# A fused graph-attention and expert kernel: norm, routing lists and row gathers rearranged, adjacency loads paced

### Which function is being tuned?

```python
# x: 2048 tokens x 256, adj: 2048 x 2048 of 0/1
n   = layernorm(x)
x   = x + masked_attention(n, adj, 8 heads of 64) @ Wo     # the "gnn"
n   = layernorm(x)
o   = attention(n, 8 heads of 32) @ Wo + bo                # the "ffn" layer
h   = layernorm(n + o) * ln1_g + ln1_b                     # the second norm
p   = softmax(h @ gate_W + gate_b); e = argmax(p); g = max(p)
y   = gelu(h @ W1[e] + b1[e]) @ W2[e] + b2[e]              # 8 experts, one per token
out = x + g * y
```

### What was edited?

Opening: from the fourth adjacency tile on, GpSimd issues a load only when the mask work on the tile three before is done; the filling of the sorted buffer is gone. Second attention: GpSimd computes the first norm of the residual plus the output bias, in place, one tile every eight steps. Tail: VectorE adds the projection in one operation instead of two; the first eight tiles are normalised on ScalarE, the others on VectorE; gain and bias of the norm are applied where the turned tiles leave PSUM; four tiles are turned between projections. Rows stay in token order: each row in HBM holds the residual and the normalised token side by side. Lists of token number and gate per slot come from 16 one-hot matmuls, and one gather per expert tile (six buffers) brings both halves of the row.

```diff
@@ opening, GpSimd
             for t in range(T):
+                if t >= 3:
+                    pool.wait_ge(s_mask, t - 2)
                 pool.dma_start(mask_rows[:, t, :], adj[t * P:(t + 1) * P, :]).then_inc(s_adj[t], 16)
-            pool.wait_ge(s_zero_in, 2)
-            pool.dma_start(sorted_d.rearrange("(j p) d -> p j d", p=P),
-                           unused_rows.unsqueeze(1).to_broadcast([P, SLOTS, ROW])).then_inc(s_zero, 16)
@@ second attention, GpSimd
+            def base_of(t):
...
+                pool.tensor_scalar(xs[:, t, :], xs[:, t, :], mv[:, t, 0:1], rstd[:, t:t + 1], ALU.subtract, ALU.mult)\
+                    .then_inc(s_base, 1)
+                pool.wait_ge(s_base, 2 * t + 1)
+                pool.tensor_tensor(xs[:, t, :], xs[:, t, :], bias_o, ALU.add).then_inc(s_base, 1)
...
+                if s % 8 == 7 and s // 8 < T:
+                    base_of(s // 8)
@@ rows into HBM, SyncE
+            for t in range(0, T, 2):
+                sp.wait_ge(s_normed[t // HALF], t % HALF + 2)
+                sp.dma_start(rows_d[t * P:(t + 2) * P, D:2 * D].rearrange("(t p) d -> p t d", p=P), ts[:, t:t + 2, :])\
+                    .then_inc(s_norm_stored, 16)
@@ second norm, VectorE
             def residual(t):
                 dve.wait_ge(F.s.proj, t + 1)
-                nc.vector.scalar_tensor_tensor(out=ts[:, t, :], in0=xs[:, t, :], scalar=rstd1[:, t:t + 1],
-                                               in1=ps[:, t % 4, 0:D], op0=ALU.mult, op1=ALU.add)\
-                    .then_inc(F.s.proj_used, 1)
+                nc.vector.tensor_tensor(ts[:, t, :], ps[:, t % 4, 0:D], xs[:, t, :], ALU.add).then_inc(F.s.proj_used, 1)
                 dve.wait_ge(F.s.proj_used, t + 1)
-                nc.vector.scalar_tensor_tensor(out=ts[:, t, :], in0=ts[:, t, :], scalar=shift[:, t:t + 1],
-                                               in1=bias_o, op0=ALU.subtract, op1=ALU.add).then_inc(s_hsum, 1)
...
+            norm_factors(s_ln2, s_sqrt2, residual, mv2, 0)
...
+            norm_factors(s_ln2, s_sqrt2, residual, mv2, 1)
+            for t in range(HALF, T):
+                nc.vector.tensor_scalar(ts[:, t, :], ts[:, t, :], mv2[:, t, 0:1], rstd[:, t:t + 1],
+                                        ALU.subtract, ALU.mult).then_inc(s_normed[1], 1)
@@ second norm, ScalarE
+            root(0)
+            act.wait_ge(s_neg_mean, 1)
+            for t in range(HALF):
+                nc.scalar.activation(ts[:, t, :], ts[:, t, :], ACT.Identity, bias=neg_mean[:, t:t + 1],
+                                     scale=rstd[:, t:t + 1]).then_inc(s_normed[0], 1)
...
+            turned_out(0)
+            turned_out(1)
+            root(1)
+            for t in range(2, T):
+                turned_out(t)
@@ turns, TensorE
+            def turned_beside(t):
+                if t == HALF + 3:
+                    pe.wait_ge(F.s.acc_out, 2 * HEADS)
+                if t >= HALF + 3 and t < T - 1:
+                    turn_hidden(t - HALF - 3)
+            output_projection(F, fwo, HEADS * UNITS, 32 * HEADS, turned_beside)
...
+            for t in range(2):
+                logits(t)
+            for t in range(T - HALF - 4, T):
+                turn_hidden(t)
+                logits(t - 2)
@@ slot lists, VectorE and TensorE
+            for part in range(A_PARTS):
...
+                nc.vector.tensor_tensor(at_place[:, ts_of, :], place_iota[:, :].unsqueeze(1).to_broadcast([P, n, P]),
+                                        place_wide[:, ts_of, :].to_broadcast([P, n, P]), ALU.is_equal)\
+                    .then_inc(s_place_part, 1)
...
+            for t in range(T):
+                pe.wait_ge(s_place_part, t // (T // A_PARTS) + 1)
+                m = pe.matmul(ps[:, 4, 0:2 * SLOTS], at_place[:, t, :], at_slot[:, t, :], start=t == 0, stop=t == T - 1)
+            m.then_inc(s_listed, 1)
@@ rows of the expert tiles, GpSimd
-            pool.wait_ge(s_route, ROUTE_ROWS)
-            for t in range(T):
-                pool.indirect_dma_start(
-                    out=sorted_d, out_offset=bass.IndirectOffsetOnAxis(ap=slot_row[:, t:t + 1].bitcast(U32), axis=0),
-                    in_=token_rows[:, t, :], in_offset=None).then_inc(s_placed, 16)
+            pool.wait_ge(s_lists, 1)
+            pool.wait_ge(s_norm_stored, 16 * T // 2)
+            def load_rows(j):
+                if j >= ROWS:
+                    pool.wait_ge(s_y, j - ROWS + 3)
+                pool.indirect_dma_start(out=rows_in[:, j % ROWS, :], out_offset=None, in_=rows_d, in_offset=tokens_of(j),
+                                        bounds_check=N - 1, oob_is_err=False).then_inc(s_rows[j % ROWS], 16)
@@ expert tiles, VectorE
             def split_input(p, j):
...
+                for k in range(KC):
+                    nc.vector.tensor_scalar(h_in[:, p, k, :], ps[:, 6 + p, k * P:(k + 1) * P], ln_cols[:, 0, k:k + 1],
+                                            ln_cols[:, 1, k:k + 1], ALU.mult, ALU.add).then_inc(s_h_in, 1)
```

More of the change, by code:

```diff
@@ L133 @@
 NORM_STEPS = NORM_ROOT + 5
-ROUTE_EXP, ROUTE_ONE_HOT, ROUTE_ROWS, ROUTE_DONE = 2, 6, 37, 41
-ROW = D + 2
+ROUTE_EXP, ROUTE_ONE_HOT, ROUTE_DONE = 2, 6, 43
+A_PARTS = 4
+ROWS = 6
 def fused_graph_ffn(nc, x, adj, gW, fW, out):
@@ L174, in fused_graph_ffn @@
         gwo = at(16, [P, 4, D], F32)
-        bias_v, bias_o, ln_g, ln_b = (at(16 + i, [P, D], F32) for i in range(4))
+        bias_v, bias_o = (at(16 + i, [P, D], F32) for i in range(2))
         fwq, fwk, fwv, fwo = (at(20 + 2 * i, [P, KC, D], F32) for i in range(4))
@@ L190, in fused_graph_ffn @@
         w_in = at(194, [P, 2, 1024], F32)
-        token_rows = at(140, [P, T, ROW], F32)
-        ts = token_rows[:, :, 0:D]
-        unused_rows = at(200, [P, ROW], F32)
+        ts = at(140, [P, T, D], F32)
         tT = at(132, [P, 4, KC, P], F32)
@@ L198, in fused_graph_ffn @@
         slot_of = at(22, [P, SLOTS, EXPERTS], F32)
+        at_place = at(124, [P, T, P], F32)
+        at_slot = at(136, [P, T, 2 * SLOTS], F32)
+        of_slot = at(23, [P, T, SLOTS], F32)
         b1_rows = at(25, [EXPERTS * FC, P], F32)
@@ L201, in fused_graph_ffn @@
         gate_b = at(25.625, [P, EXPERTS], F32)
-        sorted_in = at(124, [P, 2, D], F32)
+        rows_in = at(0, [P, ROWS, 2 * D], F32)
         sTh = at(126, [P, 2, KC, P], F16)
@@ L208, in fused_graph_ffn @@
         hid_l = at(140, [P, 2, FC, P], F16)
-        x_in = at(144, [P, 2, D], F32)
+        h_in = at(144, [P, 2, KC, P], F32)
         b2_all = at(146, [P, EXPERTS * D], F32)
@@ L218, in fused_graph_ffn @@
         ps = ctx.enter_context(nc.psum_tensor("ps", [P, 8, BLOCK], F32))
-        sorted_d = dram("sorted_tokens", [SLOTS * P, ROW], F32)
-        x1_d = dram("residual_stream", [N, D], F32)
+        rows_d = dram("residual_stream_and_norm", [N, 2 * D], F32)
         def scratch(name, width):
@@ L239, in attention_sems @@
             s.qk_stored = [sem(name + f"_qk_stored{i}") for i in range(2)]
-            s.v_stored = [sem(name + f"_v_stored{i}") for i in range(2)]
             s.loaded = [sem(name + f"_loaded{i}") for i in range(2)]
-            s.rest = [sem(name + f"_rest{i}") for i in range(2)]
             s.ones_row = sem(name + "_ones_row")
@@ L276, in fused_graph_ffn @@
         G.d, G.s = scratch("gnn", 512), attention_sems("gnn")
+        G.s.v_stored = [sem(f"gnn_v_stored{i}") for i in range(2)]
+        G.s.rest = [sem(f"gnn_rest{i}") for i in range(2)]
+        G.s.primed = sem("gnn_score_banks_primed")
+        G.s.masked = sem("gnn_score_banks_masked")
+        G.s.tail = sem("gnn_last_two_summed")
         G.ka = [at(124 + 16 * i, [P, N], F16) for i in range(2)]
@@ L337, in fused_graph_ffn @@
         gate = sb("gate", [P, T], F32)
[L338 to L341, removed]
+        row_of = sb("row_of", [P, 3, T], I32)
+        row_part = sb("row_part", [P, 2, T], F32)
+        token_number = sb("token_number", [P, T], F32)
+        place_iota = sb("place_iota", [P, P], F32)
+        slot_token = sb("slot_token", [P, SLOTS], I32)
+        gates = sb("gates", [P, SLOTS], F32)
+        ln_cols = sb("ln_cols", [P, 2, KC], F32)
+        neg_mean = sb("neg_mean", [P, T], F32)
         slot_expert = sb("slot_expert", [P, SLOTS], I32)
@@ L350, in fused_graph_ffn @@
         tmp = small[:, 48:64]
-        shift = small[:, 64:80]
-        rstd1 = small[:, 80:96]
         s_x = [sem(f"x_in{i}") for i in range(2)]
@@ L378, in fused_graph_ffn @@
         s_ln2 = sem("second_norm")
-        s_shift = sem("first_norm_factors_kept")
-        s_centred = sem("centred_tile")
+        s_base = sem("residual_with_bias")
+        s_neg_mean = sem("negative_means_scaled")
+        s_normed = [sem(f"normed_tiles_half{i}") for i in range(2)]
         s_sqrt2 = sem("second_norm_root")
-        s_h = sem("hidden_tile")
         s_hT = sem("hidden_turned")
@@ L391, in fused_graph_ffn @@
         s_b1_out = sem("b1_turned_out")
-        s_zero_in = sem("unused_rows_written")
```

(198 more changed lines are left out.)

13 lines of the change are left out of this document (removed).

### What did one profiled run look like?

One profiled execution on the slowest core, in us unless ns is written; L12 is line 12 of the kernel. 1 busy time (PEld: TensorE's weight loads), 2 busy tenths in 40 slices (PEclk: granted clock), 3 DMA queues, 4 the chain that ended last, 5 costly groups with the idle time before them and its releaser, 6 DMA issues.

```text
span 1639.5 us, 32780 instructions
## 1 busy us (share of the span) xinstructions
PE 1442.8 (88%) x12526; PEld 670.0 (41%) x12527; DVE 1051.2 (64%) x2247; ACT 952.5 (58%) x1133; POOL 1005.3 (61%) x533
## 2 busy tenths in 40 slices
PE   5598799999999999999888899999999974539996
PEld 2243344444444444432643233333333322527775
DVE  4366577767677776731647788888888429724553
ACT  2243588888888888899040166666666750113222
POOL 3000288888878888889186177777767887343332
PEclk9799999999999999999996699999999995569999
DMA  9923402020201112020176002121110036131110
GB/s 213 302 83 102 118 8 59 8 59 8 59 26 40 34 39 59 1 91 7 31 252 180 7 9 41 37 44 21 35 28 9 15 81 159 52 103 50 53 47 10
DMA packets 76921, 105.72 MB, mean 64 GB/s; under 512 B 36604, under 2 KB 53950, under 8 KB 76064
## 3 DMA queue, kind: packets, MB, share of 16 engines
q1 hardware_dynamic: 53296, 60.17, 13.8%
q0 software_dynamic: 19088, 38.72, 9.8%
q10 hardware_dynamic: 4384, 4.72, 0.9%
HBM read 82.91 MB, written 31.82 MB: 70 GB/s over the span
## 4 chain that ended last, share of the span: by engine, by line
PE 76%; DVE 11%; POOL 5%; issue 3%; DMA 3%; ACT 2%; SPq 0%; DVEq 0%; POOLq 0%; ACTq 0%
PE ps L1171 19%; PE ps L1075 13%; PE ps L1270 12%; PE ps L1119 7%; PE ps L1057 5%; POOL arena L731 4%; DVE amax L1677 4%; PE ps L1133 3%; PE ps L1443 2%; PE ps L1435 2%; PE ps L1354 2%; PE ps L1437 2%; PE ps L1067 2%; PE ps L1436 1%; DVE arena L1752 1%
## 5 line engine op out<-in xcount | busy, mean ns | idle before, releaser
L731 POOL TENSOR_TENSOR arena<-arena 128x1024 f32<-128x1024 f32 x208 | 491.8, 2364 | 265.2 <-ACT arena L955 238.7
L1171 PE MATMUL ps<-arena 128*64 128x512 f16 (+1 forms) x3072 | 388.0, 383 | 19.8 <-DVE amax L1563 14.4
L1563 DVE CUSTOM_DVE_ANT_0 arena<-ps,arena 128x512 bf16<-128x512 f32 x512 | 341.0, 691 | 90.9 <-PE ps L1171 90.2
L778 POOL TENSOR_TENSOR arena<-arena 128x1024 f32<-128x1024 f32 x128 | 302.1, 2377 | 134.0 <-ACT arena L903 120.9
L1677 DVE TENSOR_REDUCE amax<-ps 128x1 f32<-128x512 f32 x512 | 335.1, 689 | 71.0 <-PE ps L1075 67.6
L903 ACT ACTIVATE arena<-ps 128x1024 f32<-128x1024 f32 x256 | 261.6, 1025 | 192.3 <-PE ps L1075 187.0
L1075 PE MATMUL ps<-arena 96*32 96x512 f16 (+1 forms) x4096 | 300.4, 397 | 20.3 <-DVE amax L1677 10.6
L1171 PEld LDWEIGHTS ps<-arena 128*64 128x64 f16 (+1 forms) x3072 | 171.8, 109 | 315.9 <-issue 135.1
L955 ACT ACTIVATE arena<-ps 128x1024 f32<-128x1024 f32 x256 | 261.2, 1020 | 64.3 <-PE ps L1171 58.3
L933 ACT ACTIVATE ps<-arena 128x1024 f32<-128x1024 uint8 x258 | 265.1, 1028 | 10.8 <-PE ps L1221 2.7
L1270 PE MATMUL ps<-arena 128*64 128x512 f32 x1024 | 265.3, 597 | 4.4 <-ACT arena L955 4.1
(11 more groups left out here) (160 smaller groups left out, 1435.4 us busy)
## 6 DMA issues: line engine op xcount, KB each, us to landing
arena<-in_L_ffn_W POOLq DMA_DIRECT2D x32, 512.0 KB, 4.5
arena<-in_adj POOLq DMA_DIRECT2D x16, 512.0 KB, 20.5
arena<-gnn_q SPq DMA_DIRECT2D x21, 256.0 KB, 4.9
gnn_q<-arena SPq DMA_DIRECT2D x16, 256.0 KB, 7.0
gnn_k<-arena SPq DMA_DIRECT2D x16, 256.0 KB, 4.4
gnn_v<-arena ACTq DMA_DIRECT2D x16, 256.0 KB, 4.4
arena<-gnn_v SPq DMA_DIRECT2D x8, 512.0 KB, 6.0
arena<-in_L_ffn_W POOLq DMA_DIRECT2D x16, 256.0 KB, 6.1
```

Source lines behind the costliest of these rows:

```text
L731: pool.tensor_tensor(total, first, A.p[:, n % RING, :], ALU.add).then_inc(A.s.summed, 1)
L778: pool.tensor_tensor(F.sum[:, qp, g // 2 % 2, :], tiles[0], tiles[1], ALU.add).then_inc(F.s.summed, 1)
L1171: m = pe.matmul(bank[c:c + A.dim, :], weights[:, c:c + A.dim], moving, start=start, stop=stop, skip_group_check=onto)
L1563: nc.vector.tensor_tensor_reduce(out=A.junk[:, u % 2, :], in0=bank, in1=mask_rows[:, qt, mb * BLOCK:(mb + 1) * BLOCK], scale=1.0, scalar=- ...
```

### What were the times without the change?

| what | value |
| --- | --- |
| median of three runs (range) | 1642.0 us (1641.84 to 1643.19) |
| profiled execution, and its span | 1641.26 us, 1639.5 us |
| busy PE, DVE, ACT, POOL | 1442.8, 1051.2, 952.5, 1005.3 us |
| granted TensorE clock, mean | 0.938 |
| adjacency loads (16 of 512 KB), median from issue to landing | 20.5 us |
| POOL additions of the second attention, line 778, 128x1024 | 128, 2377 ns each |
| expert loop: turns of even tiles (chain of waits) | at 1485.67, 1499.78, 1514.38 us |

### What was expected?

Where the change acts, three serial stretches (opening copies, VectorE's second norm, the scatter before the experts) were taken to set the end; 11 + 23 + 3 + 10 - 3 = 44 us saved gives 1598 us, from 1582 to 1612.

### Faster or slower?

Faster: a run takes 2.9% less time than it did.

The kernel after takes 1595.03 us, the median of four runs (1590.07 to 1597.80), against 1642.6 us for the kernel before on the same chip. The ratio is 0.9707, with a 95% interval from 0.9681 to 0.9732: 48 us less. The profiled execution of the kernel after is the shortest of the four, 1590.07 us with a span of 1588.3 us, so differences between the two traces add up to 51.2 us and not to 47.6.

A forecast was written before the change was run, and what follows sets the result against it.

The forecast's parts named there:

- the norm: Second norm on VectorE, 57.0 us to the logits: with operations taken off VectorE it was to take 34 us, saving 23.
- the routing: From 1425.45 us to the first turn, 34.7 us: replacing the scatter and reload was to save 10 us.
- the limit of the new stage: Second norm: TensorE's projection becomes the limit, four matmuls a tile at 529 ns, 2.1 us a tile, 34 us for sixteen.
- the doubled clock: Output projection in the second norm: sixteen tiles would take 17 us at twice the clock, against 34 at this clock.
- the slot lists: Routing: VectorE operations (6 us), one-hot matmuls (3 to 6 more) and one gather (4), about 14 us, replace 24.2 of scatter and reload.
- The opening: First head's copies, 18.23 us in the chain: with at most three adjacency tiles ahead, 7 us, so 11 saved.
- Logits: Logits and turns after the norm, 18.0 us: four turns and two logits go ahead, saving 3 us.
- The work added to GpSimd in the second attention: 32 new GpSimd operations, about 1.2 us a tile, 19 us in all, mostly in idle time: charged 3 us.
- The expert tiles: Expert loop: stays bound by TensorE, with six buffers hiding the gathers; no saving was counted.

### Why was the prediction right, and which of its terms were not?

The time was forecast at 1598 us from 1582 to 1612, and came to 1595.03. Two of its terms were wrong by about the same amount in opposite directions: the norm saved 15 us more than forecast, the routing 12 us less. That the sum came so close is luck.

**The main cause.** The kernel became 48 us faster mainly in its second norm, which gave 37.8 of the 51.2 us between the two traces; the larger part of that, about 24 us, was time in which VectorE stood still behind GpSimd. There GpSimd splits the second expert weights with sixteen subtractions of 2.1 to 2.4 us each in the kernel before. When VectorE started an operation with two operands in SBUF, or a small copy or scaling from SBUF to SBUF, during one of them, or in some cases just before it while GpSimd issued a load, the operation lasted until the subtraction was over and 0.02 to 0.39 us longer: 2.33 us where the same operation alone took 0.49. The Trainium skill, "SBUF — State Buffer", section "SBUF: two separate sides", states that VectorE and GpSimd share a port pair under an exclusive lock, and that, if GpSimd has started first, a VectorE operation in a two-port mode, or one with two SBUF inputs beside a GpSimd operation that reads SBUF, waits for GpSimd's whole instruction. The trace agrees: 2.33 us against 0.49, while an addition with one operand in PSUM took 0.41 us inside a subtraction. With the subtractions left out of the kernel before and nothing taken from VectorE, the norm stage fell from 57.0 to 32.6 us and the kernel from 1640.83 to 1615.72 us. With the one residual addition from PSUM alone put into the kernel before, norm and logits fell from 75.0 to 45.9 us and the kernel to 1622.43 us.

The holds did not vanish, though; about half of them moved into the routing. From the norm to the first turned expert tile the kernel before takes 109.6 us with the subtractions and 85.7 without, the kernel after 71.8 and 59.5. With no subtractions in either kernel the change still saves 34.2 us (1615.72 to 1581.51). By the traces without the subtractions that part is about 10 us of copies in the opening, 10 us of routing, and 16 us of norm, turns and logits, where operations were moved or dropped.

**The norm: forecast 23 us saved, measured 37.8.** The direction was right, the size was not. The step that failed was the limit of the new stage: with part of VectorE's work gone, TensorE's output projection was to set the pace, and 34 us were charged for its sixteen tiles. For that, 529 ns, the mean duration of one matmul instruction, was taken as the pace, 2.1 us a tile of four instructions. Instructions of one group overlap. In the trace after, sixteen of them (four tiles) take 3.72 us:

```profile
1343.73 3.72 PE L1379 MATMUL ps<-arena 128*128 128x256 f32 x16 [1.75 <-DMA arena<-arena]
```

That is 0.93 us a tile, at a granted clock of 1.00 from 1337 to 1357 us (the 2.4 GHz level). Close to the 1.2 GHz level, at a granted clock of 0.55, sixteen of them took 6.65 us in the kernel before with the one residual addition, which is 1.7 us a tile and still not 2.1. In the kernel before the granted clock was 0.62 from 1350 to 1407 us, with waits for VectorE between the tiles; the forecast named 17 us for the doubled clock, but did not count on it. So the projection was not the limit. The norm stage took 19.1 us: its chain runs for 8.9 us through VectorE, with an addition and a statistics operation of about 0.8 us a tile for the first eight tiles, and then through eight scalings on ScalarE, 4.04 us. Beyond the one residual operation, the rest of the gain in norm and logits (45.9 to 35.0 us) goes with the scaling that moved to ScalarE, the gain and bias applied later, and the turns put ahead; these were not run apart.

**The routing: forecast 10 us saved, measured 2.2 us lost.** The forecast for the slot lists, which take the place of the scatter, held: with GpSimd's split left out of the kernel after, routing took 25.1 us against 34.7 before, 9.6 less. What it missed is that the split does not get shorter with the norm. It takes some 60 us from the end of the second attention: 1350.5 to 1410.2 us before, with routing from 1425, and 1337.8 to 1400.2 us after, with routing from 1373. Operations of 0.2 to 0.5 us last about 2 us each, and 11.8 us go to that: 36.9 against 25.1. The kernel after without the split takes 1581.51 us, a ratio of 0.9632 to the kernel before instead of 0.9707. The kernel before with the one residual addition shows the same shift: its unchanged routing took 43.5 us.

**The opening: forecast 11 us, measured 9.6.** The forecast was that the copies of the first head get faster when fewer adjacency loads are in flight. The copies took 8.18 us in the chain instead of 18.23, where 7 had been estimated. With all adjacency loads issued at once again, the kernel after took 1605.16 us, 10.1 more, and the copies 17.82 us. The reason given, sharing of the DMA engines, fits: from 43 to 61 us the packets of GpSimd's queue took 69.7% of the sixteen engines' time before and 38.2% after. Whether it is this sharing alone was not run apart.

**Logits: forecast 3 us, measured 2.2. The work added to GpSimd in the second attention: charged 3 us.** The second attention took 470.5 and 471.4 us in the kernels without that work, 470.1 in the kernel after, and 471.3 to 475.6 in edited kernels with it. The charge is neither confirmed nor refuted. Of the spread of the kernel after from 1590 to 1598 us, no run shows the cause.

**The expert tiles: forecast no change, measured 0.7 us less.** After the first tile, TensorE waited 0.7 us in all for gathered rows, so one gather per tile with six buffers held almost nothing up.

### What carries over to other kernels?

Before a stage on VectorE is costed, look at what GpSimd does in the same microseconds: an operation that shows several durations for one shape, and whose long ones end just after a GpSimd instruction, is held, and taking it away, or reading one operand from PSUM, is worth its held time and not its own, as long as the hold does not pass to another operation. Work that takes a fixed time in the background does not get shorter with the stage beside it, so the next stage inherits the collision; cost that stage at its new time, with the collision in it. The pace of matmuls is read from the length of a whole group in the timeline, not from the mean of one instruction.

### What was not expected of the hardware?

A held VectorE operation shows as a longer instruction and not as idle time: VectorE was busy for 55.2 of the 57.4 us from 1350.0 to 1407.4 us before, and yet some 24 of them were waits. In the routing after, a copy of 128 x 4 elements lasted 2.00 us; without the split it took 0.18. And a queue of casting loads from GpSimd slowed transfers of another engine's queue: the first head's copies, SBUF to SBUF, took a median of 12.5 us with sixteen adjacency loads queued and 4.8 us with the loads paced.
